# Second attention of a two-layer block: a step's order on TensorE changed to scores, values, transposed scores, whole projection unit

## The chip, the core and the metric

The kernel runs on one core of a Trainium2 chip. The metric is the device time of one execution in microseconds, taken as the median of several runs. Times of single instructions come from one profiled execution.

## What is computed

Two transformer layers over x of shape (8, 512, 512), in float32, conditioned by per-sequence vectors. Cut to what matters:

```python
# layer 0: one head of 512, biases, GELU on both MLP products
h = layernorm(x) * (1 + g1) + be1
x = x + a1 * (softmax((h @ Wq + bq) @ (h @ Wk + bk).T / sqrt(512)) @ (h @ Wv + bv))
h = layernorm(x) * (1 + g2) + be2
x = x + a2 * gelu(gelu(h @ W1 + b1) @ W2 + b2)
# layer 1: 16 heads of 32, rotary embedding, output projection
xn = layernorm(x) * (1 + scale_msa) + shift_msa
q, k, v = (heads(xn @ W) for W in (Wq, Wk, Wv))
q, k = (z * cos + rotate_half(z) * sin for z in (q, k))
out = merge(softmax(q @ k.T * 32 ** -0.5) @ v) @ Wo
x = x + gate_msa * out
xn = layernorm(x) * (1 + scale_mlp) + shift_mlp
x = x + gate_mlp * (gelu(xn @ W1) @ W2)
```

## The kernel before

The eight sequences go through four phases one after the other: first attention, first MLP, second attention, second MLP. Each phase is a first pass, a loop over six middle passes and a last pass, one sequence each (`over_sequences`, L306). The five engines have a program each, written out by hand in order, and meet at semaphores. A product of two float32 matrices is done as three matmuls of a high and a low part (`product`, L1101; its matmuls are L1104 to L1106).

The change touches the second attention, `c_body`. Its 16 heads form four groups of four (a "quad": four heads sit on 32 partitions each and go through TensorE side by side). A pass has 16 steps, c = 4g + t: group g, and t one of four blocks of 128 tokens. In step c TensorE issues

- **S** (`scores`, L1363): four matmuls, the scores of the next group, block t. VectorE reduces them to the maximum of each row (`maximum`, L816), a pair of heads at a time.
- **T** (`scores_t`, L1374 and L1377): the transposed scores of this group, less the maximum of the row, which a matmul with ones adds (`MR`, made by M below). ScalarE turns them into exponentials, a pair of heads at a time (`exponential`, L1056).
- **A** (`attend`, L1391): the exponentials of the step before times the values, summed over four steps in bank 6. ScalarE copies bank 6 out at the end of a group (`evacuate_o`, L1028).
- **P**, a unit: one of the projections that later steps, the next sequence or the output need (`UNITS`, L76: Q, K, V for the groups to come, O for the output of the sequence before), twelve matmuls into bank 7. They are issued as two halves, `unit_begin` before T and the rest behind it. VectorE rotates a Q or K unit (`rotate`, L805 and L806) and gates an O unit (`gated`, L831); ScalarE copies a V unit (`evacuate_v`, L1018).
- **D** (`denominators`, L1404) in steps 0, 5, 9 and 13: the sums of the exponentials. GpSimd adds up blocks ahead of it (L517, L525); ScalarE copies the result (`evacuate_sums`, L1033), and DMAs and a reciprocal (L838) make row factors of it, with which VectorE normalises (`normalise`, L843); ScalarE and VectorE split the normalised output into a high part (`normalised_hi`, L1039) and a low part (`low`, L848).
- **X** in steps 5 and 6 (L1156): transposes of the next sequence's input, whose low part VectorE makes in steps 7 and 8 (`split_x`, L660). **M** in steps 3, 7, 11 and 15 (`transpose_m`, L1410): transposes of the row maxima, copied by ScalarE (`evacuate_m`, L1023).

S, T, D, X and M write to PSUM banks 0 to 5, which are used as three pairs in rotation. `ring_order` (L81) lists the entries of a pass, `ring_pair` takes the place in this list modulo 3, and `pair_free` (L1310) makes TensorE wait for whoever reads the entry three places before: the maximum for S, the exponential for T, the copies for D, X and M.

In the first pass there are no O units; in the last there are no S in the last group and no units for sequences to come.

Of the kernel before, what the change touches and what calls it, by code (L numbers as in the profile page):

```python
# [24 lines left out]
B, S, D = 8, 512, 512  # L25
P = 128
KC = D // P
# [53 lines left out]
def ring_order():  # L81

    order = []
    for c in range(STEPS):
        g, t = divmod(c, TT)
        order += [("S", c, 0), ("S", c, 1), ("T", c, 0), ("T", c, 1)]
        if c == 0 or (t == 1 and g > 0):
            order.append(("D", g - 1))
        if c in (5, 6):
            order.append(("X", c - 5))  # L90
        if t == TT - 1:
            order.append(("M", g + 1))
    return order + [None]
# [7 lines left out]
def ring_pair(entry):  # L101

    order = RING if entry in RING else RING_FIRST
    return order.index(entry) % PAIRS
# [9 lines left out]
def build(nc, a):  # L114
    ctx = ExitStack()
    with ctx:
# [145 lines left out]
        def since(eng, semaphore, value):  # L262

            if not isinstance(value, int) or value > 0:
                eng.wait_ge(semaphore, value)
# [7 lines left out]
        def unit_used(c, first, last):  # L273

            kind, i = UNITS[c]
            return not (first if kind == "O" else last and i >= TT)
# [649 lines left out]
        def _(act):  # L926
# [85 lines left out]
            def c_body(phase, n, first, last):  # L1012
# [17 lines left out]
                def evacuate_sums(n, g, bank):  # L1030
                    act.wait_ge(c_sum, KC * n + g + 1)
                    since(act, c_den, 64 * (KC * n + g))
                    act.activation(SUMS, PS[:, bank, :], ACT.Identity).then_inc(c_sev, 1)  # L1033
# [29 lines left out]
                for c in range(STEPS):  # L1063
                    g, t = divmod(c, TT)
                    if t == 1 and not (first and g == 0):
                        if g == 0:
                            evacuate_o(n - 1, KC - 1)
                            evacuate_sums(n - 1, KC - 1, 2 * ring_pair(("D", -1)))
                        else:
                            evacuate_o(n, g - 1)  # L1070
                    if t == 2 and g > 0:
                        evacuate_sums(n, g - 1, 2 * ring_pair(("D", g - 1)))
                    exponential(c, 0)
                    exponential(c, 1)

                    kind, i = UNITS[c]
                    if kind == "V" and unit_used(c, first, last):
                        evacuate_v(i, 7)
                    if t == TT - 1 and not (last and g == KC - 1):
                        evacuate_m(g + 1)  # L1080
                    if c in (5, 6):
                        evacuate_y(*nxt, range(2 * (c - 5), 2 * (c - 4)), [2 * ring_pair(("X", k // 2)) + k % 2 for k in range(KC)])
                    if c in (6, 7):
                        split_x(*nxt, (phase, n), range(2 * (c - 6), 2 * (c - 5)))
                    if c in (0, 3) and not first:
                        normalised_hi(n - 1, 2 + (c == 3))
                    if c in (12, 13):
                        normalised_hi(n, c - 12)
# [11 lines left out]
        def _(pe):  # L1100
# [205 lines left out]
            def c_body(phase, n, first, last):  # L1306
# [39 lines left out]
                def unit_begin(c):  # L1346

                    before = c - 1
                    while before >= 0 and not unit_used(before, first, last):
                        before -= 1  # L1350
                    if before >= 0:
                        pe.wait_ge(*unit_read(n, before))
                    else:
                        pe.wait_ge(c_vev, TT * n + 2)
                    unit(c, range(2))
# [84 lines left out]
                for c in range(STEPS):  # L1440
                    g, t = divmod(c, TT)
                    used = unit_used(c, first, last)
                    if not (last and g == KC - 1):
                        scores(g + 1, t, [pair_free(("S", c, i)) for i in range(2)])
                    if used:
                        unit_begin(c)
                    scores_t(g, t, [pair_free(("T", c, i)) for i in range(2)])
                    if used:
                        unit(c, range(2, KC))
                    if c > 0:  # L1450
                        attend(n, c - 1)
                    elif not first:
                        attend(n - 1, STEPS - 1)
                        denominators(n - 1, KC - 1, pair_free(("D", -1)))
                    if t == 1 and g > 0:
                        denominators(n, g - 1, pair_free(("D", g - 1)))
                    if c in (5, 6):
                        bank = pair_free(("X", c - 5))
                        transpose_x(*nxt, range(2 * (c - 5), 2 * (c - 4)), (bank, bank + 1))
                    if t == TT - 1 and not (last and g == KC - 1):  # L1460
                        transpose_m(g + 1, pair_free(("M", g + 1)))
# [54 lines left out]
```

## Time and profile before

| | us |
|---|---|
| runs | 3002.39, 3004.01, 3007.69 (median 3004.01) |
| the profiled execution | 3001.12 |
| its span, first to last instruction | 2999.3 |
| TensorE busy | 2884.8 (96%) |
| VectorE, ScalarE, GpSimd busy | 1239.0, 950.9, 685.7 |
| second attention on TensorE, from 1283.92 to 2256.65 | 972.73 |
| granted TensorE clock, mean | 0.993 |

The second attention is about a third of the span. In the time line of an engine a group of equal instructions stands in one row; the number in brackets behind it is the idle time of the engine just before, with the engine that ended it.
### The profile page before, as it was taken

To read this page: it belongs to the slowest core of one execution; us is meant where nothing else is said; L and a number is where in the kernel's file an instruction comes from. 1 tells how busy PE (TensorE), PEld (TensorE's weight loads), DVE (VectorE), ACT (ScalarE), POOL (GpSimd) and SP (SyncE) were. 2 spreads that over 40 slices of the span, in tenths; PEclk is the share of its full clock that TensorE was granted. 3 is DMA by queue.
4 is the path that set the end of the run, shared out by engine and by line. 5 is a ranking of instruction groups with operands and counts; after the bars stand their busy time and mean duration, and the time that the engine had idled before them with its cause. 6 is when DMAs were issued, how large, how long until landed. Compare 5 with 4: busy or idle time off the path is not lost.

```text
span 2999.3 us, 39206 instructions
## 1 busy us (share of the span) xinstructions
PE 2884.8 (96%) x14845; PEld 2035.8 (68%) x14845; DVE 1239.0 (41%) x1910; ACT 950.9 (32%) x1415; POOL 685.7 (23%) x441
## 2 busy tenths in 40 slices
PE   7999999999999999989999999999989999999998
PEld 5888887788888888744444444444437888888887
DVE  5444544532222222455665556556554322122121
ACT  1232232233323333224333333343342222222221
POOL 0010000011101111044555445454450000000000
PEclk9999999999999999999999999999999999999999
DMA  5312113411001111110011010110114110111100
GB/s 201 134 46 91 45 45 118 141 53 46 14 32 45 45 45 56 46 46 26 9 57 39 25 53 11 53 57 7 57 44 141 67 46 0 45 45 45 45 32 15
DMA packets 107148, 162.73 MB, mean 54 GB/s; under 512 B 17488, under 2 KB 34104, under 8 KB 107080
## 3 DMA queue, kind: packets, MB, share of 16 engines
q1 hardware_dynamic: 107080, 161.80, 15.9%
q8 instruction: 46, 0.75, 0.1%
q14 instruction: 22, 0.18, 0.0%
HBM read 127.62 MB, written 33.88 MB: 54 GB/s over the span
## 4 chain that ended last, share of the span: by engine, by line
PE 88%; DVE 4%; issue 2%; ACT 2%; DMA 1%; POOL 1%; SPq 1%; DVEq 0%; ACTq 0%; POOLq 0%
PE psum L1104 25%; PE psum L1106 23%; PE psum L1105 23%; PE psum L1374 4%; PE psum L1363 4%; PE psum L1391 4%; PE psum L1404 2%; PE psum L1156 2%; PE psum L1377 1%; DVE row_max_heads L816 1%; DVE pe_operands L760 1%; PE psum L1128 1%; ACT work L939 1%; DVE pe_operands L660 1%; POOL work L490 1%
## 5 line engine op out<-in xcount | busy, mean ns | idle before, releaser
L1104 PE MATMUL psum<-pe_operands 128*128 128x512 f32 x3200 | 1289.7, 403 | 31.3 <-DVE pe_operands L760 11.7
L1106 PE MATMUL psum<-pe_operands 128*128 128x512 f32 x3200 | 1253.2, 392 | 0.0
L1105 PE MATMUL psum<-pe_operands 128*128 128x512 f32 x3200 | 1252.5, 391 | 0.0
L1104 PEld LDWEIGHTS psum<-pe_operands 128*128 128x128 f32 x3200 | 603.2, 188 | 327.8 <-issue 152.7
L1106 PEld LDWEIGHTS psum<-pe_operands 128*128 128x128 f32 x3200 | 603.5, 189 | 129.9
L1105 PEld LDWEIGHTS psum<-pe_operands 128*128 128x128 f32 x3200 | 604.3, 189 | 114.8
L760 DVE TENSOR_TENSOR pe_operands<-work,pe_operands 128x512 fp32r<-128x512 f32 x256 | 187.6, 733 | 1014.2 <-ACT pe_operands L997 1014.2
L816 DVE TENSOR_REDUCE row_max_heads<-psum 128x2 f32<-128x1024 f32 x256 | 301.4, 1219 | 241.9 <-PE psum L1363 240.9
L1056 ACT ACTIVATE probabilities_T<-psum 128x1024 f32<-128x1024 f32 x256 | 248.3, 1023 | 462.4 <-PE psum L1377 462.4
L490 POOL TENSOR_TENSOR work<-work 128x512 f32<-128x512 f32 x128 | 174.4, 1380 | 735.5 <-DVE work L787 403.5
L994 ACT ACTIVATE work<-psum 128x512 f32<-128x512 f32 x128 | 76.6, 598 | 471.8 <-PE psum L1106 471.8
L994 ACT ACTIVATE work<-psum,vectors_T 128x512 f32<-128x512 f32 x128 | 88.1, 688 | 423.8 <-PE psum L1106 423.8
L475 POOL TENSOR_TENSOR rstd<-var_eps,minus_half 128x4 f32<-128x4 f32 x32 | 37.0, 1156 | 739.1 <-DVE var_eps L645 739.1
L507 POOL TENSOR_TENSOR work<-work 128x512 f32<-128x512 f32 x64 | 84.1, 1313 | 410.7 <-DVE work L806 410.7
L1363 PE MATMUL psum<-rotated_qk 32*128 32x512 f32 x1024 | 147.5, 645 | 24.7 <-issue 15.5
L1374 PE MATMUL psum<-rotated_qk 32*128 32x512 f32 x1024 | 147.3, 645 | 22.7 <-DVE row_max_heads L816 16.2
L997 ACT ACTIVATE pe_operands<-work 128x512 fp32r<-128x512 f32 x256 | 161.9, 632 | 8.1
L517 POOL TENSOR_TENSOR probability_sums<-probabilities_T 128x1024 f32<-128x1024 f32 x64 | 151.4, 2371 | 8.4 <-PE psum L1404 8.4
L939 ACT ACTIVATE work<-psum,ln_shift,ln_scale 128x512 f32<-128x512 f32 x128 | 92.8, 776 | 171.2 <-PE psum L1156 171.2
L1391 PE MATMUL psum<-probabilities_T,values 128*32 128x512 f32 x1024 | 136.4, 605 | 2.5 <-ACT work L1028 1.5
L486 POOL TENSOR_TENSOR work<-work 128x512 f32<-128x512 f32 x32 | 44.4, 1387 | 378.1 <-ACT work L1010 378.1
L525 POOL TENSOR_TENSOR probabilities_T<-probabilities_T 128x1024 f32<-128x1024 f32 x48 | 116.0, 2435 | 31.4 <-PE psum L1391 30.7
(98 smaller groups left out, 1751.2 us busy)
## 6 DMA issues: line engine op xcount, KB each, us to landing
work<-in_x SPq DMA_DIRECT2D x16, 1024.0 KB, 6.3
work<-x_after_a SPq DMA_DIRECT2D x16, 1024.0 KB, 6.7
weight_stage<-in_W SPq DMA_DIRECT2D x64, 256.0 KB, 3.0
work<-x_after_b SPq DMA_DIRECT2D x16, 1024.0 KB, 5.5
work<-x_after_c SPq DMA_DIRECT2D x16, 1024.0 KB, 5.6
conditioning_weights<-in_Wc SPq DMA_DIRECT2D x6, 2048.0 KB, 12.1
work<-gates SPq DMA_DIRECT2D x32, 256.0 KB, 6.2
x_after_a<-work SPq DMA_DIRECT2D x8, 1024.0 KB, 4.3
```

Source lines behind the costliest of these rows:

```text
L490: pool.tensor_tensor(XRES[:, t], XRES[:, t], tmp[t % len(tmp)], ALU.add).then_inc(res_done, 1)
L760: dve.tensor_tensor(HL[j % 4], HID[j % 4], HH[j % 4].bitcast(F32), ALU.subtract).then_inc(m_lo[phase], 1)
L816: dve.reduce_max(MX1[:, g % 2, t, half], PS[:, bank:bank + 2, :], AX.X).then_inc(c_max, 1)
L994: act.activation(HID[j % 4], PS[:, 4 + j % 2, :], ACT.Gelu, bias=bias).then_inc(m_gelu[phase], 1)
L997: act.activation(HH[j % 4], HID[j % 4], ACT.Identity).then_inc(m_hi[phase], 1)
L1056: act.activation(PT[:, t, 2 * pair:2 * pair + 2], PS[:, bank:bank + 2, :], ACT.Exp, scale=SCALE1).then_inc(c_exp, 1)
L1104: pe.matmul(out, xh, wh, start=start, stop=False)
L1105: pe.matmul(out, xh, wl, start=False, stop=False)
L1106: return pe.matmul(out, xl, wh, start=False, stop=stop)
L1363: mm = pe.matmul(PS[:, bank[h // 2] + h % 2, :], q[rows, P * t:P * t + P], k[rows, :], start=True, stop=True)
L1374: pe.matmul(PS[:, bank[h // 2] + h % 2, :], k[rows, P * t:P * t + P], q[rows, :], start=True, stop=False)
L1391: mm = pe.matmul(PS[HD * h:HD * h + HD, 6, :], VF[:, t, cols], PT[:, t, h], start=t == 0, stop=t == TT - 1)
```

## The change

In each step of the second attention TensorE now issues S, A (and D where there is one), T and then the whole unit; X and M follow as before. D's entry in the list of bank pairs moves ahead of T's. On ScalarE the copy of the denominators moves with it: from the step behind, ahead of its exponentials, to the same step, behind its exponentials. Nothing is added and nothing is taken away.

```diff
@@ ring_order() @@
-        order += [("S", c, 0), ("S", c, 1), ("T", c, 0), ("T", c, 1)]
+        order += [("S", c, 0), ("S", c, 1)]
         if c == 0 or (t == 1 and g > 0):
             order.append(("D", g - 1))
+        order += [("T", c, 0), ("T", c, 1)]
@@ scalar, c_body @@
                     if t == 1 and not (first and g == 0):
                         if g == 0:
                             evacuate_o(n - 1, KC - 1)
-                            evacuate_sums(n - 1, KC - 1, 2 * ring_pair(("D", -1)))
                         else:
                             evacuate_o(n, g - 1)
-                    if t == 2 and g > 0:
-                        evacuate_sums(n, g - 1, 2 * ring_pair(("D", g - 1)))
                     exponential(c, 0)
                     exponential(c, 1)
+                    if c == 0 and not first:
+                        evacuate_sums(n - 1, KC - 1, 2 * ring_pair(("D", -1)))
+                    if t == 1 and g > 0:
+                        evacuate_sums(n, g - 1, 2 * ring_pair(("D", g - 1)))
@@ tensor, c_body @@
                     if not (last and g == KC - 1):
                         scores(g + 1, t, [pair_free(("S", c, i)) for i in range(2)])
-                    if used:
-                        unit_begin(c)
-                    scores_t(g, t, [pair_free(("T", c, i)) for i in range(2)])
-                    if used:
-                        unit(c, range(2, KC))
                     if c > 0:
                         attend(n, c - 1)
                     elif not first:
                         attend(n - 1, STEPS - 1)
                         denominators(n - 1, KC - 1, pair_free(("D", -1)))
                     if t == 1 and g > 0:
                         denominators(n, g - 1, pair_free(("D", g - 1)))
+                    scores_t(g, t, [pair_free(("T", c, i)) for i in range(2)])
+                    if used:
+                        unit_begin(c)
+                        unit(c, range(2, KC))
```

The instructions of VectorE, GpSimd and the DMA queue keep their order. What the move does on TensorE is seen in step 2 of a middle pass, a plain step with a K unit (`c_scores` is S's semaphore, `c_max` the maximum's, `c_exp` the exponential's, `c_qk_shuffled` the rotation's). Before:

```order
L1363 MATMUL psum<-rotated_qk 128x512 [waits c_qk_rotated,c_exp]
L1363 MATMUL psum<-rotated_qk 128x512 x3
L1352 ISA
L1104 MATMUL psum<-pe_operands 128x512 [waits c_qk_shuffled]
L1105 MATMUL psum<-pe_operands 128x512
L1106 MATMUL psum<-pe_operands 128x512
L1104 MATMUL psum<-pe_operands 128x512
L1105 MATMUL psum<-pe_operands 128x512
L1106 MATMUL psum<-pe_operands 128x512
L1323 REGISTER_ALU
L1323 REGISTER_ALU [waits c_exp]
L1374 MATMUL psum<-rotated_qk 128x512 [waits c_max]
```

Now:

```order
L1365 MATMUL psum<-rotated_qk 128x512 [waits c_qk_rotated,c_exp]
L1365 MATMUL psum<-rotated_qk 128x512 x3
L1386 REGISTER_ALU
L1393 MATMUL psum<-probabilities_T,values 32x512 [waits c_v_evacuated,c_exp]
L1393 MATMUL psum<-probabilities_T,values 32x512 x3
L1325 REGISTER_ALU [waits c_exp]
L1376 MATMUL psum<-rotated_qk 128x512 [waits c_max]
L1376 MATMUL psum<-rotated_qk 128x512 x3
L1379 MATMUL psum<-minus_max_rows,ones_r 128x512 x4
L1354 ISA
L1106 MATMUL psum<-pe_operands 128x512 [waits c_qk_shuffled]
L1107 MATMUL psum<-pe_operands 128x512
```

Six products stood between the scores (L1363) and the transposed scores (L1374), which wait for the maximum; now the four matmuls with the values stand there (L1393 between L1365 and L1376), and the products all come behind.

On ScalarE, from the second exponential of step 0 of a middle pass up to the copies at the end of that step and the start of the next (`c_denominators` is D's semaphore, `c_v_done` the V unit's, `c_attn` A's). Before:

```order
L1056 ACTIVATE probabilities_T<-psum 128x1024 [waits c_scores_T]
L1016 REGISTER_ALU
L265 ISA [waits c_v_done]
L1018 ACTIVATE values<-psum 128x512 [waits c_attn]
L1036 ISA
L1039 ACTIVATE pe_operands<-work 128x512 [waits c_attn_normalised]
L1026 REGISTER_ALU
L265 REGISTER_ALU [waits c_attn]
L1028 ACTIVATE work<-psum 128x512 [waits c_attn_lo]
L1031 REGISTER_ALU
L265 REGISTER_ALU [waits c_denominators]
L1033 ACTIVATE work<-psum 128x512 [waits c_denominators_compact]
```

Now:

```order
L1057 ACTIVATE probabilities_T<-psum 128x1024 [waits c_scores_T]
L1032 ISA
L266 ISA [waits c_denominators]
L1034 ACTIVATE work<-psum 128x512 [waits c_denominators_compact]
L1017 REGISTER_ALU
L266 ISA [waits c_v_done]
L1019 ACTIVATE values<-psum 128x512 [waits c_attn]
L1040 ACTIVATE pe_operands<-work 128x512 [waits c_attn_normalised]
L1027 REGISTER_ALU
L266 REGISTER_ALU [waits c_attn]
L1029 ACTIVATE work<-psum 128x512 [waits c_attn_lo]
```

The denominators' copy (L1033, now L1034) was last, behind the V copy, the high part and the copy of bank 6 (L1028, now L1029); now it is first, and the copy of bank 6 is last.

## Rows read from the trace of the kernel before

**Rows 1.** The page's first part: busy us (share of the span) x instructions of each engine.

```profile
PE 2884.8 (96%) x14845; PEld 2035.8 (68%) x14845; DVE 1239.0 (41%) x1910; ACT 950.9 (32%) x1415; POOL 685.7 (23%) x441
```

**Rows 2.** Busy time by stretch: stretch, its us, engines, granted clock, DMA; six passes, two single.

```profile
1414.53:2147.38 732.85, 705.91 (x4465) 333.02 (x4465) 436.76 (x564) 281.91 (x360) 368.19 (x210) 0.99 0.12 37
1658.45:1781.09 122.64, 118.18 (x745) 55.74 (x745) 72.79 (x94) 46.98 (x60) 61.38 (x35) 0.99 0.11 37
1781.09:1902.16 121.07, 116.59 (x744) 54.98 (x745) 72.80 (x94) 46.99 (x60) 61.37 (x35) 1.00 0.12 37
```

**Rows 3.** Time line, TensorE, a plain step: start us, us, engine, line, instruction, tiles [idle].

```profile
1667.59 1.14 PE L1363 MATMUL psum<-rotated_qk 32*128 32x512 f32 x8
1668.66 0.50 PE L1104 MATMUL psum<-pe_operands 128*128 128x512 f32 x1
...
1670.24 1.14 PE L1374 MATMUL psum<-rotated_qk 32*128 32x512 f32 x8
...
1671.55 0.50 PE L1104 MATMUL psum<-pe_operands 128*128 128x512 f32 x1
...
1673.14 1.06 PE L1391 MATMUL psum<-probabilities_T,values 128*32 128x512 f32 x8
1674.13 1.14 PE L1363 MATMUL psum<-rotated_qk 32*128 32x512 f32 x8
```

**Rows 4.** Time line, TensorE, a step of the first pass without a unit.

```profile
1353.34 1.14 PE L1363 MATMUL psum<-rotated_qk 32*128 32x512 f32 x8
1355.89 1.09 PE L1374 MATMUL psum<-rotated_qk 32*128 32x512 f32 x5 [1.41 <-DVE row_max_heads L816]
```

**Rows 5.** Time line, TensorE, two S with one whole unit between, first pass.

```profile
1289.51 1.14 PE L1363 MATMUL psum<-rotated_qk 32*128 32x512 f32 x8
...
1293.53 1.14 PE L1363 MATMUL psum<-rotated_qk 32*128 32x512 f32 x8
```

**Rows 6.** Chain of waits, first pass: start us, us, denominators of two parts.

```profile
1371.03 1.72 PE psum L1404 x16
```

**Rows 7.** Time line, TensorE and VectorE around the end of a K unit.

```profile
1621.21 1.06 PE L1391 MATMUL psum<-probabilities_T,values 128*32 128x512 f32 x8
1621.32 0.69 DVE L805 TENSOR_TENSOR rotated_qk<-psum,work 128x512 f32<-128x512 f32 x1 [2.11 <-PE psum L1106]
...
1621.94 0.73 DVE L806 STREAM_SHUFFLE work<-psum 128x512 f32<-128x512 f32 x1
...
1622.56 0.23 DVE L838 RECIPROCAL denominators_inv<-denominators 128x16 f32<-128x16 f32 x1
```

**Rows 8.** Time line, TensorE, S of step 6 in a middle pass.

```profile
1584.41 1.14 PE L1363 MATMUL psum<-rotated_qk 32*128 32x512 f32 x8 [1.86 <-issue]
```

**Rows 9.** Time line, ScalarE, exponentials of the plain step of rows 3.

```profile
1671.77 1.94 ACT L1056 ACTIVATE probabilities_T<-psum 128x1024 f32<-128x1024 f32 x2 [3.37 <-PE psum L1377]
```

**Rows 10.** Time line around T of step 4, and L848 undisturbed in an earlier step.

```profile
1548.43 0.68 DVE L848 TENSOR_TENSOR pe_operands<-work,pe_operands 128x512 fp32r<-128x512 f32 x1
...
1687.80 0.60 ACT L1023 ACTIVATE minus_max_rows<-psum 128x512 fp32r<-128x512 f32 x1 [0.51 <-PE psum L1410]
1687.81 5.12 POOL L525 TENSOR_TENSOR probabilities_T<-probabilities_T 128x1024 f32<-128x1024 f32 x2
...
1688.94 1.79 DVE L848 TENSOR_TENSOR pe_operands<-work,pe_operands 128x512 fp32r<-128x512 f32 x1 [1.99 <-ACT pe_operands L1039]
...
1691.92 1.14 PE L1374 MATMUL psum<-rotated_qk 32*128 32x512 f32 x8 [1.51 <-DVE row_max_heads L816]
```

**Rows 11.** Time line, VectorE's x split and GpSimd's sum, steps 7 and 8.

```profile
1597.92 1.28 DVE L660 TENSOR_TENSOR pe_operands<-work,pe_operands 128x512 fp32r<-128x512 f32 x2
...
1600.22 4.68 POOL L525 TENSOR_TENSOR probabilities_T<-probabilities_T 128x1024 f32<-128x1024 f32 x2 [2.25 <-PE psum L1391]
```

**Rows 12.** Busy time by stretch: two waits in the first pass, and behind step 6.

```profile
1353.34:1364.40 11.06, 7.49 (x62) 2.54 (x61) 8.31 (x9) 6.75 (x11) 9.47 (x5) 1.00 0.08 24
1585.00:1590.00 5.00, 5.00 (x27) 2.48 (x19) 2.36 (x2) 0.00 (x0) 0.21 (x1) 0.66 0.02 2
```

## The prediction

> **What bounds the kernel now.** I read the page's busy times first, then the busy time by stretch, then the time line of single steps of the second attention. TensorE is busy 2884.8 of 2999.3 us [rows 1]: what counts is whether it issues without a gap. The change touches one stage only, eight passes over the second attention. Its six middle passes take 732.85 us, 122.14 each; a pass at full clock takes 121.07 [rows 2]. A pass has 16 steps. I write S for the four score matmuls, A for the four with the values, T for the transposed scores, P for the unit's twelve products, D for the denominators, M and X for the transposes, and S(c) for the S of step c.
>
> A plain step shows how tightly it is packed [rows 3]: S to the first half of P 1.07, that half to T 1.58, T 1.31, the second half 1.59, A 0.99, together 6.54 us with no gap. The half unit between S and T is not idle filling. The banks go round in three pairs, and an entry takes the pair of the entry three before it. In S S T T the second T takes the first S's pair of the same step, so T waits until VectorE has reduced that pair. Where a step of the first pass has no unit, this wait is seen bare: T starts 2.55 us after S, 1.41 of them idle, for the maximum [rows 4]; six steps in the trace read 2.55 to 2.65. The plain step has T at 2.65: hidden, with 0.1 to spare.
>
> **The change, part by part.** Per middle pass, against the 121.07.
>
> 1. P in one piece. Halves cost 1.58 + 1.59 = 3.17. A whole unit already stands between two S of the first pass: 4.02 from S to S [rows 5], less 1.07, is 2.95. Gain 0.22, times 16: -3.5.
>
> 2. The maximum. Between S and T now stand 1.07 + 0.99 = 2.06 us of work, and T can't start before 2.55. T, P and the next S all stand behind it, and ScalarE's exponentials with T. Loss 0.49 in each step without D: 12 of 16, +5.9. S before A and A before T do not occur in the kernel before; whatever these two changes of form cost up to 0.49 is inside this wait. In the four steps with D the banks go S S D T T, and T waits for both maxima: 2.55 + 1.13 = 3.68, against 2.06 + 1.72 for D [rows 6] = 3.78. Nothing lost.
>
> 3. Rotations. VectorE starts rotating a Q or K unit 0.11 after the last product's successor has started, and takes 1.24; a reciprocal adds 0.24 [rows 7]. That successor was A; it is now the next S, so rotation and maximum meet. The maximum starts 1.35 instead of 1.17 after S in steps 2, 3, 10 and 11, and 0.24 later still in 2 and 11: 4 x 0.18 + 2 x 0.24 = +1.2. Steps 6 and 7 have X between, and lose nothing.
>
> 4. The denominators' copy. Before, S of step 6 idles 1.86 us for it [rows 8], D and X standing right ahead. Now D comes before T, and the copy follows the two exponentials, which end 1.53 + 1.94 = 3.47 after T's start [rows 9]; with a copy of 0.6 it ends at 4.07, and S follows at 1.31 + 2.95 = 4.26 or, behind X, later. The wait goes: -1.9. The DMAs behind the copy start about where they did; the reciprocal at its side waits for no DMA in rows 7, so I cost their shift at nothing. If ScalarE ran 0.2 later, S would wait by as much as it exceeds that.
>
> 5. Three waits across engines. A of step 1 needs the attention copy out of bank 6, which on ScalarE now stands behind the denominators' copy and the V copy (end of P plus 0.6): ready some 1.8 us after S where A could start at 1.07; the 0.7 it waits replaces the 0.49 before T, +0.2. A of step 13 needs the same copy, which waits for the low part that VectorE makes after rotating Q5: 0.11 + 1.24 + 0.68 + 0.60 = 2.63 after S [rows 7, 10], where A could start at 1.07, +1.6. In step 14 the maximum stands behind a low part and a rotation, +0.8 beyond the 0.49. Together +2.6.
>
> 6. Step 4. Before, T waits 1.51 [rows 10]: the last low part (L848) follows the V copy, M's copy and the high part on ScalarE, then needs 1.79 instead of 0.68 us, because GpSimd's sum (L525) has begun. With P ending at S's door that chain starts later relative to T. If the low part gets in before the sum, T idles 1.25; if the sum is first, VectorE waits out half of it, 2.4, and T idles 3.2. The two come within 0.1 us of each other, so I take the middle, 2.2: less the 1.51, less the 0.49 already counted, +0.2 (-0.75 to +1.2).
>
> 7. Step 8. In step 7 VectorE splits the next x (L660): two pieces, 1.28 together, free, because the sum starts only 2.3 us later, having waited for A of step 7 [rows 11]. Now A comes early in the step, so the sum starts as soon as the exponential allows, right behind the sum before it, and each piece waits out 2.34 us of GpSimd. The gate product and the maximum of step 8 queue behind them: T idles 3.9, +3.4 beyond the 0.49; if VectorE gets one piece in first, 2.1, +1.6. I take 3.4, since every link has its row.
>
> Sum: -3.5 + 5.9 + 1.2 - 1.9 + 2.6 + 0.2 + 3.4 = +7.9, a pass of 129.0.
>
> 8. The clock. A fall costs 122.64 - 121.07 = 1.57 [rows 2]; the granted clock reads 0.66 over the 5 us behind the wait of step 6 [rows 12], that is, part at 1.2 and part at 2.4 GHz. Four of the six middle passes pay it. Two waits of 1.41 and 1.42 within 11 us, with no product between, left it at 1.00 [rows 12]. So the 0.49s cost nothing more, and the 3.9 I price at one fall, 1.5 a pass: 130.5.
>
> The Trainium skill ("TensorE: Matmul & The Clock Gate", the section on a second failure mode, depth-cycling) says that small idles between matmul groups, one per round through the PSUM banks, made the clock swing between its two levels; this change puts one into most steps. By it the sum would be that of the third rival below; the trace of the kernel before, with its two waits of 1.4 at full clock, speaks against it at this size of idle.
>
> Six passes: 6 x 130.5 - 732.85 = +50. The first pass has no O units: 12 merged units (-2.6), step 6 (-1.7), eight plain waits (+3.9), rotations (+1.2), steps 13 and 14 (+2.4), step 8 (+2.9), and its T(0) now waits for both maxima (+1.1): +7. The last: ten units (-2.2), step 6 (-1.7), steps 1 to 7 (+4.0), step 8 (+3.9), and at its end, where no S or P is left, A waits for the exponentials at 3.47 and T stands behind it, 4.46 from T to T instead of about 3.4, three times (+3.2): +7. A fall in each, +3. **Sum +67.** The profiled execution took 3001.1 (span 2999.3); the median of the runs is 3004.0, 0.1% above. 3001.1 + 67 = 3068 us.
>
> **The rivals.** (a) The wait is shorter than I read: the maximum of the first pair is done by 2.06 us after S, because its two heads end before the other two. Then T never waits, the chains of points 3 and 5 to 7 start earlier and fit, and points 1 and 4 remain: -5.4 a pass, 6 x 115.7 - 732.85 = -39, and -4 in each of the first and last, -47: 2954. It decides at 2.06. For it: a semaphore is raised for each pair; against it: six bare steps at 2.55 or more. (b) The collisions of points 6 and 7 fall the light way and the clock holds: -0.95 - 1.8 - 1.5 a pass, times eight, is -34: 3034; with no stall at all in step 8, another 1.6 x 8, 3021. For it: these are ties of tenths. (c) Waits in most steps make the clock fall more often, at step 4 too: +1.5 x 8 = 3080; at two of the lesser waits besides, +24, 3104. Against it: the last case of point 8. (d) It evens out within 0.2%, about 6 us, which is what a measurement of this kernel can tell: points 1 and 4 would have to balance points 2 and 3, which they nearly do (-5.4, +7.1), with 5 to 7 costing nothing.
>
> **How the numbers follow.** Forecast as summed 0.62, its own range 3045 to 3090; (b) 0.15; (c) 0.12; something slower in another place 0.03; (d) 0.03; (a) 0.05. Faster 0.05, same 0.03, slower 0.92. The range runs from between the two prices of (b), 3028, to nearly all of (c), 3102.
>
> **What would show it.** Right: idle before T (now L1376), released by the maximum, about 0.5 in steps 3, 6, 7, 12, 15; S to T 2.55; P 2.95 in one run; no wait of 1.86 before S of step 6; the longest idles before T of steps 8 and 4; A of step 13 waiting for the bank 6 copy. Wrong: T at 2.1 after S, passes under 121, or passes beyond 135 with the clock at 0.9.

## The result and the profile after

The changed kernel takes 3056.67 us (median of four runs, 3054.98 to 3057.96) against 3004.31 before: ratio 1.0174, 95% interval 1.0162 to 1.0187. The forecast was slower, 3068, with a range of 3028 to 3102. Sign and range held. The size came out 11 us high, and the terms behind it are off by more than that, in both directions, so that the sum is nearer than its parts.

The page's first part, answering [rows 1]: TensorE is busy 16 us less than before, in a span 55 us longer.

```profile
PE 2868.9 (94%) x14845; PEld 2052.9 (67%) x14845; DVE 1232.3 (40%) x1910; ACT 948.6 (31%) x1415; POOL 690.2 (23%) x441
```

Busy time by stretch of the changed kernel, for [rows 2]: the six middle passes, an undisturbed pass, one with a fall of the clock, the last pass up to its last A, the first pass (stretch, us, the engines' busy time, granted clock, DMA).

```profile
1424.84:2187.91 763.07, 684.48 (x4465) 345.12 (x4465) 426.70 (x564) 280.13 (x360) 370.72 (x210) 0.99 0.11 36
...
1552.20:1678.14 125.94, 112.82 (x744) 56.73 (x745) 71.10 (x94) 46.68 (x60) 61.77 (x35) 1.00 0.11 36
...
1805.54:1933.00 127.46, 114.34 (x744) 57.86 (x745) 71.11 (x94) 46.69 (x60) 61.80 (x35) 0.99 0.11 35
...
2187.91:2308.23 120.32, 99.00 (x636) 44.89 (x636) 63.40 (x78) 44.99 (x57) 51.72 (x27) 0.91 0.12 38
1304.02:1424.84 120.82, 103.05 (x665) 49.51 (x665) 66.03 (x85) 46.43 (x58) 55.24 (x31) 0.95 0.06 17
```

The middle passes lost 763.07 - 732.85 = 30.2 us, the first 120.82 - 112.65 = 8.2, the last 120.3 - 105.7 = 14.6, and 2.1 had gone by at its first step, 1.9 of it ahead of the stage, where nothing was changed; no run explains that part. Together 55, the difference of the spans. Where it went on TensorE is seen in the groups by line (busy and mean; idle time ahead, and what ended most of it). Before, T had 22.7 us of idle time ahead of it and A 2.5; S had 24.7, which fell.

```profile
L1376 PE MATMUL psum<-rotated_qk 32*128 32x512 f32 x1024 | 150.7, 658 | 72.8 <-DVE row_max_heads L817 67.4 <-issue 5.5
L1365 PE MATMUL psum<-rotated_qk 32*128 32x512 f32 x1024 | 148.8, 651 | 18.3 <-ACT minus_max_rows L1024 6.3 <-issue 4.5 <-POOL rotated_qk L510 3.6
L1393 PE MATMUL psum<-probabilities_T,values 128*32 128x512 f32 x1024 | 140.1, 619 | 28.2 <-ACT work L1029 22.1 <-ACT probabilities_T L1057 6.1
```

The time line of step 12, a plain step [rows 3], and the start of step 13 in the undisturbed pass:

```profile
1645.87 1.14 PE L1365 MATMUL psum<-rotated_qk 32*128 32x512 f32 x8
...
1646.94 1.07 PE L1393 MATMUL psum<-probabilities_T,values 128*32 128x512 f32 x8
1647.04 2.35 DVE L817 TENSOR_REDUCE row_max_heads<-psum 128x2 f32<-128x1024 f32 x2 [0.58 <-PE psum L1365]
1648.32 1.14 PE L1376 MATMUL psum<-rotated_qk 32*128 32x512 f32 x8 [0.32 <-DVE row_max_heads L817]
...
1649.62 0.50 PE L1106 MATMUL psum<-pe_operands 128*128 128x512 f32 x1
...
1652.57 1.14 PE L1365 MATMUL psum<-rotated_qk 32*128 32x512 f32 x8
...
1653.91 0.67 DVE L849 TENSOR_TENSOR pe_operands<-work,pe_operands 128x512 fp32r<-128x512 f32 x1
...
1654.68 0.60 ACT L1029 ACTIVATE work<-psum 128x512 f32<-128x512 f32 x1 [2.34 <-DVE pe_operands L849]
1655.42 1.06 PE L1393 MATMUL psum<-probabilities_T,values 128*32 128x512 f32 x8 [1.71 <-ACT work L1029]
```

T starts 2.45 after S (2.46 in the other plain steps), 0.32 of it idle, released by the maximum (L817). P is 2.95 in one run. In step 13 A waits 1.71 for bank 6, whose copy waits for the low part (L849) behind the rotation.

The time line around D in step 5 and S of step 6, where before stood the wait of 1.86 [rows 8]. The denominators' copy (L1034) ends at 1599.72, 3.95 after T; X starts at 1599.97, and no wait is left.

```profile
1595.77 1.14 PE L1376 MATMUL psum<-rotated_qk 32*128 32x512 f32 x8
...
1599.12 0.60 ACT L1034 ACTIVATE work<-psum 128x512 f32<-128x512 f32 x1
...
1599.97 1.03 PE L1158 MATMUL psum<-identity,work 128*128 128x128 f32 x8
...
1600.93 1.14 PE L1365 MATMUL psum<-rotated_qk 32*128 32x512 f32 x8
```

The time line of steps 4 [rows 10] and 8 [rows 11]: the low part takes 2.30 beside GpSimd's sum (L526), and T idles 2.79. In step 8 the first piece of x's split (L661) starts with the sum and the pair takes 3.46; T idles 1.71.

```profile
1583.60 5.10 POOL L526 TENSOR_TENSOR probabilities_T<-probabilities_T 128x1024 f32<-128x1024 f32 x2
...
1584.21 2.30 DVE L849 TENSOR_TENSOR pe_operands<-work,pe_operands 128x512 fp32r<-128x512 f32 x1 [3.81 <-ACT pe_operands L1040]
...
1587.69 1.14 PE L1376 MATMUL psum<-rotated_qk 32*128 32x512 f32 x8 [2.79 <-DVE row_max_heads L817]
...
1612.17 2.02 DVE L823 TENSOR_SCALAR minus_max<-row_max_heads 128x16 fp32r<-128x16 f32 x1
...
1614.09 3.46 DVE L661 TENSOR_TENSOR pe_operands<-work,pe_operands 128x512 fp32r<-128x512 f32 x2
1614.11 5.65 POOL L526 TENSOR_TENSOR probabilities_T<-probabilities_T 128x1024 f32<-128x1024 f32 x2
...
1619.34 1.14 PE L1376 MATMUL psum<-rotated_qk 32*128 32x512 f32 x8 [1.71 <-DVE row_max_heads L817]
```

### The profile page after: what moved, and what is told of

Same layout as the page of the kernel before. It is cut to its first block, busy times and chain, and to the rows that moved or that the text cites. A ratio compares the mean times of both kernels' runs of the same rounds, so it can differ in the third digit from the quotient of the medians.

```text
span 3054.1 us, 39194 instructions
## 1 busy us (share of the span) xinstructions
PE 2868.9 (94%) x14845; PEld 2052.9 (67%) x14845; DVE 1232.3 (40%) x1910; ACT 948.6 (31%) x1415; POOL 690.2 (23%) x441
## 4 chain that ended last, share of the span: by engine, by line
PE 82%; DVE 7%; issue 4%; ACT 3%; DMA 1%; POOL 1%; SPq 0%; DVEq 0%; ACTq 0%; POOLq 0%
PE psum L1106 23%; PE psum L1108 22%; PE psum L1107 22%; PE psum L1376 5%; DVE row_max_heads L817 3%; PE psum L1365 2%; PE psum L1406 2%; PE psum L1393 2%; PE psum L1158 1%; PE psum L1379 1%; DVE work L807 1%; DVE pe_operands L761 1%; PE psum L1130 1%; ACT work L940 1%; ACT probabilities_T L1057 1%
## 5 line engine op out<-in xcount | busy, mean ns | idle before, releaser
L817 DVE TENSOR_REDUCE row_max_heads<-psum 128x2 f32<-128x1024 f32 x256 | 299.6, 1211 | 151.3 <-PE psum L1365 151.3
L1376 PE MATMUL psum<-rotated_qk 32*128 32x512 f32 x1024 | 150.7, 658 | 72.8 <-DVE row_max_heads L817 67.4
L1376 PEld LDWEIGHTS psum<-rotated_qk 32*128 32x128 f32 x1024 | 41.6, 187 | 189.6 <-DVE row_max_heads L817 139.6
L1393 PE MATMUL psum<-probabilities_T,values 128*32 128x512 f32 x1024 | 140.1, 619 | 28.2 <-ACT work L1029 22.1
L1365 PE MATMUL psum<-rotated_qk 32*128 32x512 f32 x1024 | 148.8, 651 | 18.3 <-ACT minus_max_rows L1024 6.3
```

The lines of the kernel that those rows point to most:

```text
L817: dve.reduce_max(MX1[:, g % 2, t, half], PS[:, bank:bank + 2, :], AX.X).then_inc(c_max, 1)
L1365: mm = pe.matmul(PS[:, bank[h // 2] + h % 2, :], q[rows, P * t:P * t + P], k[rows, :], start=True, stop=True)
L1376: pe.matmul(PS[:, bank[h // 2] + h % 2, :], k[rows, P * t:P * t + P], q[rows, :], start=True, stop=False)
L1393: mm = pe.matmul(PS[HD * h:HD * h + HD, 6, :], VF[:, t, cols], PT[:, t, h], start=t == 0, stop=t == TT - 1)
```

## The experiments

The traces left three questions. Is the wait for the maximum of its own step what the change costs, or the collisions in VectorE's queue that come with it? Is each collision what the prediction says it is? And does the part that gained (D ahead of T) gain alone?

**e1: half of P back between S and T.** Everything else stays as changed.

```diff
+                    if used:
+                        unit_begin(c)
                     scores_t(g, t, [pair_free(("T", c, i)) for i in range(2)])
                     if used:
-                        unit_begin(c)
                         unit(c, range(2, KC))
```

> The changed kernel with one thing undone: the first half of the unit is issued ahead of T again, so TensorE's order is S, A, (D), half unit, T, half unit. Theory (the loss is T waiting for the maximum of its own step): S to T becomes 1.07 + 1.00 + 1.58 = 3.65 us, longer than the 2.46 at which the maximum is done, so T of the plain steps waits for nothing; steps 8 and 14 lose their waits too, step 4 keeps about 1.3, steps 1 and 13 keep 0.8 and 1.7. A middle pass is 120 to 122 us instead of 125.9, the whole 2990 to 3015 us, although the merged unit is given up. Rival (the loss comes from the early A, the denominators' copy behind the exponentials, or the clock): those are all still there, so the time stays above 3040 us, or above 3056 for the lost merge.

Measured: 3056.50 us, ratio 1.0178 (1.0161 to 1.0195), as slow as the changed kernel: a clear miss. The waits before T did go (72.8 us to 10.5 in all; T at 3.65 after S with no wait in plain steps), but others took their place. With half of P ahead of T, T to the next S is 2.96 of work instead of 4.25, less than the exponentials and the copy behind them need. The time line of e1 at step 1:

```profile
1684.85 1.94 ACT L1057 ACTIVATE probabilities_T<-psum 128x1024 f32<-128x1024 f32 x2 [7.98 <-PE psum L1379]
...
1686.68 0.60 ACT L1034 ACTIVATE work<-psum 128x512 f32<-128x512 f32 x1
...
1687.52 1.14 PE L1365 MATMUL psum<-rotated_qk 32*128 32x512 f32 x8 [1.29 <-ACT work L1034]
```

S waits 1.29 for the copy, and so it goes behind each D (1.15 before X in step 5, 1.04 in steps 10 and 14). The whole unit behind T was not only cause of the wait before T, it was cover for the copy.

**e9: e1 with the copy ahead of the exponentials.**

```diff
-                    exponential(c, 0)
-                    exponential(c, 1)
                     if c == 0 and not first:
                         evacuate_sums(n - 1, KC - 1, 2 * ring_pair(("D", -1)))
                     if t == 1 and g > 0:
                         evacuate_sums(n, g - 1, 2 * ring_pair(("D", g - 1)))
+                    exponential(c, 0)
+                    exponential(c, 1)
```

> e1 with one thing more: ScalarE copies the denominators ahead of the two exponentials of the same step, not behind them. If the copy behind the exponentials is what S (X in step 5) waited for in e1, the four waits of 1.29, 1.15, 1.04 and 1.04 go, a pass is about 123.1 instead of 127.6, and the time 3018 to 3026. The copy then takes 0.6 from the exponentials of those steps, so up to half of the gain may come back as waits of S for them: 3035. If the copy is not the cause, the pass stays at 127.5 and the time at 3056.

Measured: 3025.89 us, ratio 1.0069 (1.0054 to 1.0085); a pass is 124.1 instead of 127.6. All four waits for the copy are gone, so that reading of e1 stands. The pass gained 3.5 and not their 4.5, since two other waits grew: A of step 1 for bank 6 (1.12 instead of 0.25) and P of step 14 for a rotation (1.01 instead of 0.36). What A ahead of P still costs here are the waits for bank 6 (1.12 and 1.71) and of S for the exponentials (0.33, 0.54, 0.45).

**e2: A behind P**, so that T waits bare: S, D, T, P, A.

```diff
-                    if c > 0:
-                        attend(n, c - 1)
-                    elif not first:
-                        attend(n - 1, STEPS - 1)
+                    if c == 0 and not first:
                         denominators(n - 1, KC - 1, pair_free(("D", -1)))
...
                         unit(c, range(2, KC))
+                    if c > 0:
+                        attend(n, c - 1)
+                    elif not first:
+                        attend(n - 1, STEPS - 1)
```

> The suspected wait made bare: order S, (D), T, whole unit, A, so that nothing stands between S and T in a plain step. Theory: T still can't start before about 2.5 us after S, the idle in front of it grows from 0.3 to about 1.4 us, and a plain step is 2.46 + 1.31 + 2.95 + 0.99 = 7.7 us; a middle pass 138 to 143 us, the whole 3150 to 3190 us. Rival (T's wait is only the form change between S and A, or the time that A takes to settle, which goes with A out of the way): S to T shrinks to below 2 us and the time falls below 3056.

Measured: 3110.57 us, ratio 1.0354 (1.0336 to 1.0371): the right sign, less than expected. In plain steps T starts 2.46 after S as in the changed kernel, now with 1.31 idle, and the step is 7.70 instead of 6.70. So the maximum sets T's start whatever stands between, and A fills 1.00 of the wait. The total falls short because with A late the waits of steps 1, 8, 13 and 14 beyond this one are gone. The time line of e2 at S and T of step 10:

```profile
1788.43 1.14 PE L1365 MATMUL psum<-rotated_qk 32*128 32x512 f32 x8
1790.89 1.14 PE L1376 MATMUL psum<-rotated_qk 32*128 32x512 f32 x8 [1.31 <-DVE row_max_heads L817]
```

**e3 and e4: one collision away.** e3 moves the last low part behind the maxima of step 4, e4 moves x's split one step later.

```diff
+                    if c == 4 and not first:
+                        low(n - 1, 3)
...
-                    if c == 3 and not first:
-                        low(n - 1, 3)
```

```diff
-                    if c == 7:
-                        split_x(seq(*nxt), range(2))
                     if c == 8:
                         normalise(n, 0)
+                        split_x(seq(*nxt), range(2))
+                    if c == 9:
                         split_x(seq(*nxt), range(2, KC))
```

> The changed kernel with VectorE's last low part of the sequence before taken from the end of step 3 to behind the maxima of step 4. Theory: T of step 4 then starts about 2.5 us after S instead of 4.9, in seven passes 17 us, and the falls of the clock in step 4 go with it: 3032 to 3042 us. Rival (step 4 waits for GpSimd's sum or for M's copy, not for the low part): T of step 4 stays at 4.9 and the time within 5 us of 3057.

> The changed kernel with VectorE's split of the next x moved one step on, from steps 7 and 8 to steps 8 and 9. Theory: the pieces no longer stand between GpSimd's sum and the maximum of step 8, T of step 8 starts 2.5 us after S instead of 3.85, in eight passes 11 us, with a fall of the clock or two: 3040 to 3048 us. Rival (the collision moves with the split into step 9): T of step 9 comes later by what step 8 gains, and the time stays within 5 us of 3057.

Measured: e3 3033.55 us, ratio 1.0106 (1.0089 to 1.0123); e4 3046.85, ratio 1.0142 (1.0125 to 1.0159). Both as expected. In both the T in question starts 2.46 after S, 0.32 idle, like any plain step. In e3 the low part is no faster, it only stands where nobody waits for it, as the time line of e3 shows in step 4:

```profile
1581.29 1.14 PE L1376 MATMUL psum<-rotated_qk 32*128 32x512 f32 x8 [0.32 <-DVE row_max_heads L817]
...
1582.28 2.65 DVE L849 TENSOR_TENSOR pe_operands<-work,pe_operands 128x512 fp32r<-128x512 f32 x1
```

In e3, with the wait of 2.79 gone, no middle pass has a fall of the clock (123.64 to 123.76 each, clock 1.00), though step 8 keeps its 1.71; in e4, which keeps the 2.79, each has one behind step 4.

**e5: both together.**

> The changed kernel with the two edits of e3 and e4 together: the last low part behind the maxima of step 4, and the split of x one step later. If the two waits (T of step 4 and of step 8) are separate costs, their gains add: 3057 less 23 less 10, about 3024 (3018 to 3030), a middle pass of about 122.3, T 2.46 after S in both steps. What is then left over the kernel before, some 20 us, is the wait of 0.32 to 0.8 in the other steps, A of step 13 and the end of the last pass. If instead one of them only hid the other, or if the split meets the low part in a new place, the sum falls short: 3030 to 3040.

Measured: 3022.17 us, ratio 1.006 (1.0045 to 1.0076). e3 gave 23.1 and e4 9.8; together 34.5. They are separate costs.

**e12: the low parts of steps 12 and 13.** This tests point 5.

```diff
-                    if c == 13:
+                    if c == 12:
+                        low(n, 0)
+                    if c == 14:
                         low(n, 1)
...
-                    if c == 12:
-                        low(n, 0)
```

> The changed kernel with two low parts moved on VectorE: that of step 12 ahead of the rotation, that of step 13 behind the maxima of step 14. If A of step 13 waits for the copy of bank 6, and that copy for the low part behind the rotation, as the prediction has it, the wait of 1.71 falls to 0 to 0.2; T of step 14 (1.24) falls to 0.5 to 0.8, since only a rotation is then ahead of the maximum. A pass loses 2.0 to 2.3, nine times with the end of the last pass counted twice: 3037 to 3042 instead of 3057. If the copy is late for another reason (ScalarE's own queue), only the gain of step 14 is left: 3051 to 3054.

Measured: 3039.92 us, ratio 1.012 (1.0103 to 1.0137), as expected. The time line of e12 at A of step 13 and T of step 14: the low part now ends ahead of the shuffle, the copy follows, A idles 0.21 instead of 1.71, and T 0.48 instead of 1.24.

```profile
1646.63 0.69 DVE L849 TENSOR_TENSOR pe_operands<-work,pe_operands 128x512 fp32r<-128x512 f32 x1 [2.07 <-ACT pe_operands L1040]
1647.41 0.60 ACT L1029 ACTIVATE work<-psum 128x512 f32<-128x512 f32 x1 [0.82 <-DVE pe_operands L849]
...
1648.16 1.07 PE L1393 MATMUL psum<-probabilities_T,values 128*32 128x512 f32 x8 [0.21 <-ACT work L1029]
...
1657.73 1.14 PE L1376 MATMUL psum<-rotated_qk 32*128 32x512 f32 x8 [0.48 <-DVE row_max_heads L817]
```

**e13: e5 and e12 together**, that is, TensorE and ScalarE as changed, four places of VectorE's order mended.

> e5 and e12 together: every wait of the changed kernel that came from the order of VectorE's queue is mended, and what is left is T waiting for the maximum of its own step, 0.3 to 0.8 in most steps. By the sum of the parts 3022 less 15 to 20: 3002 to 3007, a pass of about 120.2, which is the kernel before within its noise. If it comes out under 2990, the wait for the maximum costs less than its twelve idles say (the whole P and the cheaper M and X would have paid for it); over 3015, the parts do not add.

Measured: 3003.22 us (12 runs), ratio 1.0002 (0.9993 to 1.001). The parts add: 34.5 and 16.8 make 51.3, and 53.5 was measured. With four pieces of VectorE's work moved, the changed order is as fast as the kernel before.

**e6: the denominators' part alone.** The kernel before, with D and its entry in the ring ahead of T, and its copy behind the exponentials: S, half of P, D, T, half of P, A.

```diff
                     if used:
                         unit_begin(c)
+                    if c == 0 and not first:
+                        denominators(n - 1, KC - 1, pair_free(("D", -1)))
+                    if t == 1 and g > 0:
+                        denominators(n, g - 1, pair_free(("D", g - 1)))
                     scores_t(g, t, [pair_free(("T", c, i)) for i in range(2)])
```

> The kernel before with the denominators' part alone: D and its copy before T and behind the exponentials, halves of P and the place of A as before. If T to the next S (3.89, measured in the kernel before) is nearly long enough for exponentials and copy (4.07 after T), the wait of 1.86 before S of step 6 goes with its falls of the clock, and S (X in step 5) waits 0.2 to 0.4 after each D step: a pass of 119.5 to 120.5, 2985 to 2998 in all. If the copy behind the exponentials costs here what it costs in e1 (about 1.1 in each of four steps), the pass is 123 to 124 and the whole 3010 to 3020, and the moved D is itself part of the loss.

Measured: 3000.62 us (11 runs), ratio 0.9989 (0.9979 to 0.9998): between the two expectations. The wait of step 6 went, and no pass has a fall of the clock any more, but a pass is 121.97, not 120. Two things took it back. S of step 1 waits 0.29 for the copy, and the four D steps are 0.2 to 0.3 longer apart from that, which was not taken apart. The other nobody expected, and the time line of e6 at step 14 shows it:

```profile
1764.34 0.69 DVE L849 TENSOR_TENSOR pe_operands<-work,pe_operands 128x512 fp32r<-128x512 f32 x1 [5.49 <-ACT pe_operands L1040]
1764.95 0.68 DVE L806 TENSOR_TENSOR rotated_qk<-psum,work 128x512 f32<-128x512 f32 x1
...
1765.56 0.72 DVE L807 STREAM_SHUFFLE work<-psum 128x512 f32<-128x512 f32 x1
...
1766.34 0.50 PE L1106 MATMUL psum<-pe_operands 128*128 128x512 f32 x1 [1.35 <-DVE work L807]
```

The copy behind the exponentials pushes the high part on ScalarE back, the low part waits for it, the rotation stands behind the low part, and the next unit needs the bank that the rotation reads: 1.35.

**e10 and e11: what the parts give on the kernel before.** e10 is e6 with the copy ahead of the exponentials (as in e9) and the low part of e3; e11 moves one line more:

```diff
-                    if c == 13:
-                        low(n, 1)
...
                     if c == 12:
                         low(n, 0)
+                    if c == 13:
+                        low(n, 1)
```

> The kernel before with three parts: D ahead of T, the copy of the denominators ahead of the exponentials, and the last low part behind the maxima of step 4. Undone against before are the wait of 1.86 before S of step 6 and the one of 1.58 before T of step 4: a pass of about 117.6 instead of 121.1 and no fall of the clock behind step 6, 2965 to 2978 in all. If D ahead of T costs TensorE a wait (D's operands late in steps 0, 5, 9 and 13, up to 0.5 each), 2980 to 2995; if the copy ahead of the exponentials only moves the wait to the next S, 2995 to 3005.

> e10 with one line moved: in step 13 VectorE makes the low part behind the rotation of that step, not ahead of it. In e10 the first products of step 14 wait 0.98 for that rotation, which stands behind the low part, which waits for ScalarE. If that queue is the cause, the wait goes and the pass is 119.0 instead of 119.97, the whole 2986 less 8, 2978 (2976 to 2981). If the rotation itself is late for another reason, 2986 as before.

Measured: e10 2986.19 us, ratio 0.9939 (0.9925 to 0.9952), slower than its first expectation by 8 or more. It lies in the second range, but not for the reason given there, since no D of a middle pass has idle time ahead of it: P of step 14 still waits 0.98 for the rotation, P of step 4 0.56 for the low part. e11, written after that reading, 2977.00, ratio 0.9906 (0.989 to 0.9922), as expected: the wait of step 14 is gone. The time line of e11 there:

```profile
1516.91 0.69 DVE L806 TENSOR_TENSOR rotated_qk<-psum,work 128x512 f32<-128x512 f32 x1 [3.98 <-PE psum L1108]
...
1518.15 0.67 DVE L849 TENSOR_TENSOR pe_operands<-work,pe_operands 128x512 fp32r<-128x512 f32 x1
...
1518.87 0.50 PE L1106 MATMUL psum<-pe_operands 128*128 128x512 f32 x1
```

e11 is faster than both kernels. In it and in e13 most of the waits for VectorE's queue are mended (e11 keeps the 0.56 of step 4). Both have D ahead of T. They differ in TensorE's order (halves of P around T against A ahead of T and P whole), in the place of ScalarE's copy and in the pieces of VectorE's work that were moved; no run parts these three. They are 26 us apart: six middle passes take 713.56 in e11 and 720.49 in e13, the first pass 111.83 and 118.56, and from the start of the last pass to the end of the kernel it is 10.6 more in e13. Most of the 26 lies where units are missing, in the first and the last pass. The last pass of e13 still has a wait of 2.51 before S of step 10 and one of 4.05 before A of step 13, both for ScalarE.

## Why the prediction came out as it did

Per middle pass the prediction had +7.9 without the clock; the undisturbed pass shows 125.94 - 121.07 = +4.9. Term by term, from the steps of that pass:

| point | predicted | measured | from |
|---|---|---|---|
| 1, P whole | -3.5 | -3.5 | P 2.95 |
| 2, wait for the maximum | +5.9 | +4.8 | T 2.46 after S against S and A of 2.06, 12 steps |
| 3, rotations ahead of it | +1.2 | +1.2 | T at 2.89, 2.77, 2.70, 2.71 in steps 2, 3, 10, 11 |
| 4, wait of step 6 | -1.9 | -1.9 | copy ends 3.95 after T, X at 4.20 |
| 5, steps 1, 13, 14 | +2.6 | +3.1 | 0.47, 1.71, 0.92 |
| 6, step 4 | +0.2 | +0.9 | T 4.93 after S; 2.47 over a plain step, 1.58 before |
| 7, step 8 | +3.4 | +1.4 | T 3.85 after S |
| not priced: M and X behind a whole P | 0 | about -0.8 | M to S 0.39 against 0.46, X to S 0.96 against 1.02, P to M shorter; step 15 0.1 longer |
| not priced: P of step 9 | 0 | -0.3 | waited 0.33 for the gate of the O unit of step 8 (L831), now for nothing |

The row behind the last line, from the time line of TensorE in an undisturbed pass of the kernel before, step 9:

```profile
1852.22 0.49 PE L1104 MATMUL psum<-pe_operands 128*128 128x512 f32 x1 [0.33 <-DVE work L831]
```

- Points 1, 3, 4 and 5 held, and e12 shows that the chain of point 5 is the right one: rotation, low part, copy of bank 6, A.
- **Point 2 held as a mechanism** (e1 takes the wait away, e2 makes it bare) and was 0.1 a step too dear. The six bare steps, of which rows 4 show one, read 2.55 to 2.65, and all lie in the first and the last pass; in the middle passes T starts at 2.46 in plain steps, in the last pass at 2.54. Why it is sooner in the middle passes no run tells. Rival (a) fell with this: T does wait.
- **Point 7 is the step that was mis-sized most.** It took the heavy end, +3.4, since every link had its row. The light end came: the first piece of the split got in with the sum, not behind it. The link that failed is that the sum starts right behind the sum before it with nothing of VectorE's between: VectorE had been held since 1612.17 by the row maxima's negation (L823, 2.02 instead of 0.27 at 1642.51) and went on when the sum before ended.
- **Point 6 took the middle, and the heavy way came** (idle 2.79 of the 3.2 priced), inside its bounds. Of rival (b)'s two ties one fell its way.
- **Point 8**: a fall costs 127.46 - 125.94 = 1.5. The prediction put one in each pass, behind step 8; five of the six middle passes have one, three behind step 4's 2.79 and two behind step 8's 1.71. Rival (c) fell for the middle passes: none has two, and no other wait has one behind it. In the page "TensorE: Matmul & The Clock Gate" of the Trainium skill, the section on depth-cycling has idles between the matmul groups of a bf16 kernel that make the clock swing; here twelve steps of each middle pass of e13 have an idle of 0.3 to 0.8 before T or A, and its granted clock over all six passes is 1.00 (the row below, busy time by stretch of e13), so for idles of this size the trace does not agree.

```profile
1419.38:2139.87 720.49, 678.34 (x4464) 339.79 (x4465) 420.98 (x564) 280.14 (x360) 363.37 (x210) 1.00 0.12 38
```

- **The first pass** was predicted at 7 and a fall of 1.5, and lost 8.2, which is luck in part: its step 0 alone lost 3.4 instead of 0.9 without the clock (T idles 2.49 there, and the granted clock is below 1.00 for about 10 us instead of 4), and step 8 lost 1.4 instead of 2.9, with a second fall in it.
- **The last pass** was predicted at the same and lost 14.6: the second term that was mis-sized. Of this 9.1 lie behind the start of step 11, where the sum had 3.2. Three waits of the last pass, in the time line of the changed kernel:

```profile
2268.37 1.43 PE L1365 MATMUL psum<-rotated_qk 32*128 32x512 f32 x8 [2.51 <-ACT work L1034]
...
2288.09 1.94 PE L1393 MATMUL psum<-probabilities_T,values 128*32 128x512 f32 x8 [4.05 <-ACT work L1029]
...
2296.60 1.93 PE L1393 MATMUL psum<-probabilities_T,values 128*32 128x512 f32 x8 [2.02 <-ACT probabilities_T L1057]
```

In step 10 S stands right behind T, without a P, and waits 2.51 for the denominators' copy: point 4's sentence on a late ScalarE, in a place where the cover is missing. A of step 13 waits 4.05, where before it waited 1.47 and T stood ahead of it: its chain (exponentials, high part, low part, copy; no rotation here) has no S, P or T of its step left to hide behind. And the last steps run from T to T in 5.25 instead of the 4.46 predicted, since behind these waits the clock falls: A of step 14 takes 1.93. Priced was one fall; the pass has one at each of the three waits above, one at step 4's 2.74 and one at the 2.03 before A of step 15, while before it had none. Busy time by stretch over the end of the pass:

```profile
2283.00:2308.00 25.00, 15.13 (x88) 3.94 (x80) 4.59 (x5) 9.69 (x12) 8.09 (x4) 0.73 0.30 106
```

So the sign was right, and the mechanism was half of it. The prediction gave the wait for the maximum the largest term, with its price in the middle passes. There P in one piece, the wait of step 6, M and X pay for it: with the collisions mended a middle pass is 120.1, less than before (e13). The collisions of steps 4, 8, 13 and 14 make the loss of the middle passes (e3 23.1 us, e4 9.8, e12 16.8 in the whole kernel). The four pieces of VectorE's work that e13 moves cost the changed order 53.5 us, as much as the whole loss of 52. That does not clear the order itself: step 4 collided before the change too, and against e11, which has most of its own collisions mended and D ahead of T as well, e13 still loses 26 us, most of them where units are missing. How much of these 26 is A ahead of T, the whole P or the place of ScalarE's copy stays open.

## What to carry to other kernels

When work is moved on the engine that bounds, look at every other engine whose order stays as written: here four pieces of VectorE's work met new neighbours, cost as much as the whole change, and gave it back when moved by a step or less. Work moved from ahead of a wait to behind it is cover at both places: ask of each half what it covered (e1: the copy, not only the maximum). A part of a change that gains on paper is worth its own run, as e6 showed a wait that only turned into others, until the copy and two low parts were moved as well (e11, 0.9906).

## What the runs showed of the hardware

- VectorE and GpSimd hold each other up both ways. A low part takes 0.68 alone [rows 10] and 2.30 or 2.65 beside GpSimd's sum. In step 8 the sum reads 5.65 with the split starting at its side, and 4.72 in e4, where the split is elsewhere. The page "SBUF — State Buffer" of the Trainium skill, section "Who interferes with whom", has it that the order of issue decides which of the two blocks. The trace agrees: in step 4 the sum had started 0.61 ahead and the low part was held, in step 8 the first piece got in at the sum's start and the sum took 0.93 longer.
- A small instruction is held as well: L823, 16 elements in each partition, took 2.02 with GpSimd's sum under way and 0.27 where it started ahead of the sum.
- The same wait did not always bring a fall of the clock. The waits of steps 4 and 8 stand in all six middle passes of the changed kernel (2.79 and 1.71); the fall comes behind the one in three passes, behind the other in two, and in the pass from 1552.20 behind neither. The two stretches below (busy time by stretch) take in the end of step 4's wait and what follows it, in the first and in the second middle pass. Waits of up to 1.72 in every middle pass of e1, 1.71 in every one of e3, and 1.31 in eleven steps of each of e2 had none behind them.

```profile
1459.00:1464.00 5.00, 3.62 (x16) 1.86 (x17) 4.28 (x7) 0.92 (x2) 2.39 (x1) 0.66 0.00 0
1585.00:1590.00 5.00, 2.31 (x16) 1.38 (x17) 5.00 (x6) 0.75 (x1) 3.70 (x2) 1.00 0.00 0
```
